# Last quarter of each FFN round moved one quarter step later in the product stages of a fused Macaron block

### Which function is being tuned?

```python
def ffn(x):                       # M = 64 channels, INNER = 16 units each
    s = x @ Win + bin_
    h = relu(s[..., None] * W1 + b1)
    g = einsum('btmh,mh->btm', h, W2) + b2
    return g @ Wout + bout
def attn(x):                      # 16 heads
    q, kk = x @ Wq + bq, x @ Wk + bk
    pooled_q = softmax-weighted sum of q over the sequence
    pooled_k = the same of kk * pooled_q
    return (pooled_k * q) @ Wt + bt + q
x = x + 0.5 * ffn(layernorm(x))
x = x + attn(layernorm(x))
x = x + 0.5 * ffn(layernorm(x))
```

### Which lines change?

The last quarter of a round (units 12 to 15) is summed in quarter b = 0 of the next step, behind products(k + 1, 0). Everything that used to come after it or reads its result moves one quarter step later on all engines: outputs, corrections and updates with x3, corrected and updated (late(k, b) gives the quarter that they belong to), projections from b = 1 to b = 2, variance1 and rescaled by one, ScalarE's ffn_out to the start of the next step behind ln_exp and one square, its squares of updated blocks, row and the squares of loaded blocks by about one. moments, scaled, ffn_in, inner and inner_act keep their places. The second sequence gets an eleventh step, which holds only the last block's outputs. The list `units` follows the same order. No operation is added or removed.

```diff
--- before
+++ after
@@ -193,7 +193,7 @@
     def n_steps(si):
-        return NT + lag + 3 if joined(si) else NT + 2
+        return NT + lag + 3 if joined(si) else NT + 3
@@ -275,6 +275,10 @@
+    def late(k, b):
+        return (k, b - 1) if b > 0 else (k - 1, 3)
...
@@ -774,24 +779,25 @@
         def phase_c(si):
             for k in range(n_steps(si)):
                 f = step_round.get((si, k))
-                x = k - lag - 2 if joined(si) and 0 <= k - lag - 2 < NT else None
+                before = step_round.get((si, k - 1))
                 for b in range(4):
                     if k < NT:
                         products(si, k, b)
                     if b > 0 and f is not None:
                         ffn_sum(f, 4 * b - 4, 4 * b)
-                    if 0 <= k - 2 < NT:
-                        outputs(si, k - 2, b)
-                    if x is not None:
-                        if b == 0:
-                            corrections(si, x)
-                        updates(si, x, b)
+                    if b == 0 and before is not None:
+                        ffn_sum(before, 12, FI)
+                    j, jb = late(k, b)
+                    if 0 <= j - 2 < NT:
+                        outputs(si, j - 2, jb)
+                    if joined(si) and 0 <= j - lag - 2 < NT:
+                        if jb == 0:
+                            corrections(si, j - lag - 2)
+                        updates(si, j - lag - 2, jb)
                     if b == 0 and f is not None:
                         ffn_in(f)
-                    if b == 1 and (si, "p", k - lag, 0) in unit_no:
+                    if b == 2 and (si, "p", k - lag, 0) in unit_no:
                         projections(si, k)
-                if f is not None:
-                    ffn_sum(f, 12, FI)
@@ -1264,19 +1269,21 @@
-                    if 0 <= k - 2 < NT:
-                        x3(k - 2, b)
-                    if xt is not None:
-                        if b == 0:
+                    j, jb = late(k, b)
+                    if 0 <= j - 2 < NT:
+                        x3(j - 2, jb)
+                    if joined(si) and 0 <= j - lag - 2 < NT:
+                        xt = j - lag - 2
+                        if jb == 0:
                             corrected(si + 1, xt, pair("w", xt, 0)[0])
-                        updated(si + 1, xt, b, pair("x", xt, b))
-                    if b == 0 and rt is not None:
+                        updated(si + 1, xt, jb, pair("x", xt, jb))
+                    if b == 1 and rt is not None:
                         variance1(si + 1, rt)
-                    if b == 1 and pt is not None:
+                    if b == 2 and pt is not None:
                         projected(si + 1, pt, pair("p", pt, 0)[0])
                     if f is not None:
                         inner(f, 4 * b, 4 * b + 4)
-                    if b == 1 and rt is not None:
+                    if b == 2 and rt is not None:
                         rescaled(si + 1, rt)
@@ -1446,39 +1453,48 @@
+                before = step_round.get((si, k - 1))
...
                 if rt is not None:
-                    sq_x1(rt, 3)
+                    sq_x1(rt, 2)
+                if before is not None:
+                    for p in rounds[before]:
+                        if p[0] == "c":
+                            e.wait_ge(S["p_o"], 8 * (si * NT + p[2]))
+                            ffn_out(p, go_s, kapc_s)
+                        else:
+                            t = p[2]
+                            e.wait_ge(S["p_mm"], 8 * (si * NT + t + 1))
+                            ffn_out(p, gte_s[0:64, t * TT:(t + 1) * TT], kapc_s)
                 if k < NT:
                     sq_x2(k, 0)
                 if f is not None:
                     ffn_in(f)
                     inner_act(f, 3)
                 if rt is not None:
+                    sq_x1(rt, 3)
                     inverse1(si + 1, rt)
-                if xt is not None:
-                    sq_x1(xt, 0)
                 if k < NT:
                     sq_x2(k, 1)
+                if f is not None:
+                    inner_act(f, 7)
+                if pt is not None:
+                    sq_x0(pt, 0)
+                    sq_x0(pt, 1)
                 if rt is not None:
                     i = unit_no[si, "p", k - lag, 0]
                     row(si + 1, rt, pb[2 * (i % 2) + 1])
-                if f is not None:
-                    inner_act(f, 7)
                 if xt is not None:
-                    sq_x1(xt, 1)
-                if pt is not None:
-                    sq_x0(pt, 0)
-                    sq_x0(pt, 1)
+                    sq_x1(xt, 0)
                 if k < NT:
                     sq_x2(k, 2)
                 if f is not None:
                     inner_act(f, 11)
                 if xt is not None:
-                    sq_x1(xt, 2)
+                    sq_x1(xt, 1)
...
```

More of the change, by code:

```diff
@@ L284, in build_in @@
                     units[si].append(("m", k, b))
-                if 0 <= k - 2 < NT:
-                    units[si].append(("o", k - 2, b))
-                if joined(si) and 0 <= k - lag - 2 < NT:
-                    if b == 0:
-                        units[si].append(("w", k - lag - 2, 0))
-                    units[si].append(("x", k - lag - 2, b))
-                if joined(si) and b == 1 and (0 <= k - lag < NT or 0 <= k - lag - 3 < NT):
+                j, jb = late(k, b)
+                if 0 <= j - 2 < NT:
+                    units[si].append(("o", j - 2, jb))
+                if joined(si) and 0 <= j - lag - 2 < NT:
+                    if jb == 0:
+                        units[si].append(("w", j - lag - 2, 0))
+                    units[si].append(("x", j - lag - 2, jb))
+                if joined(si) and b == 2 and (0 <= k - lag < NT or 0 <= k - lag - 3 < NT):
                     units[si].append(("p", k - lag, 0))
@@ L1255, in phase_c @@
                 ft = a_ffn(si, k)
-                xt = k - lag - 2 if joined(si) and 0 <= k - lag - 2 < NT else None
                 rt = k - lag - 3 if joined(si) and 0 <= k - lag - 3 < NT else None
@@ L1488, in phase_c @@
                     sq_x2(k, 3)
-                if f is not None:
-                    for p in rounds[f]:
-                        if p[0] == "c":
-                            e.wait_ge(S["p_o"], 8 * (si * NT + p[2]))
-                            ffn_out(p, go_s, kapc_s)
-                        else:
-                            t = p[2]
-                            e.wait_ge(S["p_mm"], 8 * (si * NT + t + 1))
-                            ffn_out(p, gte_s[0:64, t * TT:(t + 1) * TT], kapc_s)
         phase_a()
```

### Where does the old version spend its time?

The page is one execution under the profiler, slowest core; times in us unless marked ns, Lnnn a source line. Parts: engine busy times, 40 slices in busy tenths (PEclk is TensorE's granted clock), DMA queues, the critical chain, the costliest instruction groups (busy, mean ns, idle before and its releaser), DMA issues.

```text
span 947.6 us, 16007 instructions; the slowest of 8 cores (944.6 to 947.6 us)
## 1 busy us (share of the span) xinstructions
PE 710.8 (75%) x5006; PEld 337.9 (36%) x5006; DVE 528.3 (56%) x1364; ACT 395.6 (42%) x774; POOL 32.4 (3%) x50
## 2 busy tenths in 40 slices
PE   1367777745679998898889666536679989888884
PEld 1344435212234444444334223113234444444431
DVE  3465786753432356667766766553342455666665
ACT  0755886350202143455665566741111243333331
POOL 1100000000000000000000001000000000000000
PEclk9976887556579999999898765555579999999995
DMA  8999700833500635886646557804400002222224
GB/s 220 136 192 169 118 1 1 137 42 80 99 1 1 89 65 140 153 171 144 128 115 134 135 133 140 150 1 95 84 0 1 1 1 90 89 90 90 90 90 178
DMA packets 30551, 89.91 MB, mean 95 GB/s; under 512 B 3778, under 2 KB 4034, under 8 KB 28804
## 3 DMA queue, kind: packets, MB, share of 16 engines
q0 software_dynamic: 18736, 44.37, 31.5%
q1 hardware_dynamic: 11732, 44.50, 12.7%
HBM read 97.58 MB, written 35.65 MB: 141 GB/s over the span
## 4 chain that ended last, share of the span: by engine, by line
PE 64%; DVE 18%; issue 10%; ACT 5%; DMA 3%; DVEq 1%; ACTq 0%; POOL 0%; POOLq 0%
PE pb L711 25%; PE pb L475 8%; PE pb L681 5%; DVE xN_s L991 5%; PE pb L729 3%; PE pb L720 3%; DVE hbuf_s L919 3%; DMA wxt_s<-woutT_l 3%; PE pb L573 2%; DVE r_s L1248 2%; PE pb L714 2%; PE pb L665 2%; ACT junk_s L1308 2%; PE pb L602 1%; PE pb L760 1%
## 5 line engine op out<-in xcount | busy, mean ns | idle before, releaser
L1308 ACT ACTIVATE junk_s<-xN_s 128x1024 bf16<-128x1024 bf16 x192 | 202.5, 1054 | 189.2 <-DVE xN_s L1183 164.9
L711 PE MATMUL pb<-m_s,xT_s 128*128 128x512 bf16 x1024 | 265.0, 388 | 0.6 <-DVE r_s L1248 0.6
L1183 DVE SCALAR_TENSOR_TENSOR xN_s<-pb,stat_r,xN_s 128x512 bf16<-128x512 f32 x128 | 96.1, 751 | 123.7 <-PE pb L720 123.5
L475 PE MATMUL pb<-hbuf_s,w2d_s 128*128 128x256 bf16 (+1 forms) x432 | 103.1, 327 | 62.4 <-DVE hbuf_s L919 60.9
L711 PEld LDWEIGHTS pb<-m_s,xT_s 128*128 128x128 bf16 x1024 | 98.3, 99 | 124.2 <-issue 20.2
L919 DVE TENSOR_SCALAR hbuf_s<-sT_s,inner_s,nb_s 128x256 bf16<-128x256 bf16 (+1 forms) x356 | 102.9, 356 | 10.2 <-ACT sT_s L1326 9.9
L714 PE MATMUL pb<-m_s,xT_s 128*128 128x66 bf16 x512 | 99.0, 193 | 0.0
L1248 DVE TENSOR_TENSOR r_s<-pb,xN_s 128x512 f32<-128x512 f32 x128 | 82.1, 685 | 20.3 <-PE pb L729 20.1
L991 DVE TENSOR_TENSOR xN_s<-pb,xN_s 128x512 bf16<-128x512 f32 x128 | 82.4, 685 | 13.2 <-PE pb L737 8.9
L475 PEld LDWEIGHTS pb<-hbuf_s,w2d_s 128*128 128x128 bf16 x432 | 42.7, 99 | 121.4 <-issue 110.1
L1333 ACT ACTIVATE hbuf_s<-sT_s,inner_s 128x256 bf16<-128x256 bf16 (+1 forms) x76 | 49.3, 649 | 36.3 <-PE pb L475 33.3
(11 more groups left out here) (207 smaller groups left out, 706.2 us busy)
## 6 DMA issues: line engine op xcount, KB each, us to landing
out<-r_s SPq DMA_DIRECT2D x64, 512.0 KB, 2.7
xN_s<-xN POOLq DMA_DIRECT2D x8, 1024.0 KB, 22.9
xT_s<-xT POOLq DMA_DIRECT2D x8, 1024.0 KB, 14.0
xN_s<-xN POOLq DMA_DIRECT2D x16, 512.0 KB, 7.4
r_s<-wqT_l SPq DMA_DIRECT2D x1, 4096.0 KB, 19.8
r_s<-wkT_l POOLq DMA_DIRECT2D x2, 2048.0 KB, 31.4
r_s<-wq_l POOLq DMA_DIRECT2D x2, 2048.0 KB, 16.8
m_s<-wk_l POOLq DMA_DIRECT2D x2, 2048.0 KB, 19.1
```

What stands on the lines that cost most here:

```text
L475: e.matmul(pb[7][:, ffn_cols(f)], w2d_s[:, unit_par(f, u), :], h_slot(f, u), start=(u == 0), stop=(u == FI - 1)).then_inc(S["p_dg"], 1)
L711: e.matmul(out[:], xT_s[:, k, c, blk(b)], m_s[:, c, half(v)], start=(c == 0), stop=False)
L1183: e.scalar_tensor_tensor(out=xN_s[:, nb, half(v)], in0=banks[v][:], scalar=stats["r1"][:, nb:nb + 1], in1=xN_s[:, nb, half(v)], op0=ALU.mu ...
L1308: e.activation(out=junk_s[:], in_=xN_s[:, nb, :], func=AF.Square, bias=0.0, scale=1.0, accum_out=stats[key][:, nb:nb + 1]).then_inc(S[name ...
```

### How long did it take before?

| | |
|---|---|
| median of 3 runs | 949.36 us (948.98 to 950.5) |
| the profiled execution's own time | 949.12 us |
| its span, slowest of 8 cores | 947.6 us (others from 944.6) |
| TensorE busy | 710.8 us, 75% |
| VectorE busy | 528.3 us, 56% |
| ScalarE busy | 395.6 us, 42% |
| mean granted TensorE clock | 0.816 of full |
| phase C of sequence 0 | 314.6 to 630.4 us |
| phase C of sequence 1 | 737.5 to 947.6 us |

### Did it help?

The kernel now needs 3.3% less time.

The changed kernel takes 918.5 us (median of four runs, 917.85 to 918.87) against 949.4 us for the kernel before (four runs, 948.98 to 950.5): the ratio is 0.9672, with a 95% interval of 0.9655 to 0.9689. A second series on another chip gave 918.7 us and 0.9677 (0.9664 to 0.9691). The profiled execution took 918.14 us, with a span of 916.5.

What follows compares the result with a forecast made beforehand. Product steps were taken as bound by TensorE plus short waits, steps without products by a TensorE, VectorE, ScalarE round trip. Terms -13.0 - 12.9 - 5 + 5 + 0.4 = -25.5 from 949.36 gave 924 us, range 913 to 938.

Steps and rivals of the forecast that it cites:

- Second sequence, -13.0: Second sequence's product steps: last quarter's sum covered by products, 2.3 us per boundary for k = 2 to 6, 1.5 at k = 1.
- First sequence, -12.9: First sequence's product steps: waits and slow sums go at boundaries 1 to 6, 1.5 to 2.3 us each.
- boundaries 5 and 6: First sequence, VectorE behind: wait 2.31 and slow sum 0.83, together 3.1; worked through as 2.3 us gained each.
- Clock, -5: Product steps: five falls of granted clock, 1.73 us lost in one; three of five come back, between 0 and 8.5 us.
- Steps without products, +5: First sequence, k = 8 to 13: no cover and ScalarE's order make them 5 us longer, ends 0 and +10.
- End, +0.4: End of the kernel: go_s waits for two outputs matmuls behind the last sum, 0.4 us longer.
- The phase between: From first sequence's last row to second sequence's products: the prediction's sum has no term for it.
- Queues, 0: POOL's and SP's DMA queues: moved loads and output DMAs cost 0; without ScalarE's cover up to 3 us twice.
- (a): Waits go but clock falls stay, or first sequence's full steps keep half their gain; 5 to 8 less, 930; chance 0.25.
- (b): Steps without products: round trip gives more back, 16 us lost for 5, so 935; chance 0.12.
- (c): Wait only changes place: line 462 waits what line 475 waited; time within 2 us, 949; chance 0.03.
- (d): Slower: near-gapless matmuls on all eight cores lower the granted clock; 998 us; chance 0.03.

Runs made afterwards that it cites:

- Experiment 1: Changed order in the second sequence only, the first as in the kernel before: 934.29 us, ratio 0.9848.
- Experiment 2: Changed order in the first sequence only, the second as in the kernel before: 931.68 us, ratio 0.9820.
- experiment 5: Kernel before plus twelve unused 256-column matmuls ahead of the last quarter in ten rounds holding only the second FFN: 944.12 us, ratio 0.9944.
- experiment 3: Kernel before with only the last quarter's sum and ScalarE's evictions moved behind products(k + 1, 0); outputs, corrections, updates, projections stay: 927.14 us, ratio 0.9773.
- experiment 9: Changed kernel, old order in steps without products, the moved quarter's outputs and updates caught up inside step 7: 917.75 us, ratio 0.9669.
- experiment 7: Changed kernel with ScalarE's old order (inner_act(7) before square and inverse1, squares later) in steps without products only: 917.85 us, ratio 0.9665.
- experiment 10: Kernel before with only ScalarE's order changed, ln_exp ahead of the evictions (ffn_out): 947.77 us, ratio 0.9983.
- experiment 4: Changed kernel with ScalarE's evictions (ffn_out) exchanged to stand ahead of ln_exp and one square: 971.01 us, ratio 1.0233.

### Why was the prediction right, and where it was not?

**Second sequence, -13.0.** Measured -15.3 for its products, of which 1.7 is the clock's fall at 799.35, which no longer comes. The rest, -13.6, is right by mechanism and by size: 21.55 us per step for 21.5 forecast, 0.36 of waiting for 0.35. Experiment 1 shows the same 15.3 us with the first sequence untouched.

**First sequence, -12.9: right by mechanism, too large.** Measured -20.2, and more of it is clock than the slow groups of line 711 show. In the kernel before the granted clock stands at 0.50 for 20.5 us of this stage (376.1 to 379.5, 403.4 to 406.8, 461.4 to 464.8, 471.7 to 475.1, 495.6 to 502.4). The last of these stretches, in the view of the earlier trace rows:

```profile
495.57:502.39 6.82, 5.96 (x15) 2.16 (x16) 3.75 (x19) 3.71 (x10) 1.16 (x2) 0.50 0.82 165
```

TensorE is busy for 19.0 of the 20.5 us, and half of that, 9.5 us, is my estimate of what the lower clock cost. Core 1 of the same execution bears it out: it has fewer falls, 4.9 us by the same count, and its stage is 207.2 us long for 211.4. So about -10.7 is left for the waits and the slow sums behind them, where -12.9 was forecast; TensorE's waits in this stage fall from 19.3 to 9.9 us. Two parts were mis-sized. At boundaries 5 and 6 the slow sum (1.86 for 1.03) was counted whole as a gain of the cover, but both lie in stretches at 0.50; the one at 430.81, behind a wait of 1.65 us at full clock, takes 1.24. And line 467 waits more than the forecast 0.35 at several boundaries (0.90, 1.11, 0.88), 4.6 us in all for 3.7 before. A full step takes 29.8 us, just outside the 30 to 32 that I had said. Experiment 2 shows the same stage alone.

**Clock, -5: the term that was mis-sized most.** Every fall went. By the estimate above that is -9.5 in the first sequence and -1.7 in the second, -11.2 in all, more than the 8.5 that the prediction had kept as the upper bound. It had priced a fall by one group of eight matmuls, had counted five of them, and had treated each as a draw on its own. The clock alone would put the time 6.2 us under the forecast; that it came out only 5.5 under it is in part luck, since the waits of the first sequence gave 2.2 less than forecast and smaller terms went either way. Why no fall is left is in part shown. The changed order leaves only waits of 1.34 us or less in the product stages (the longest are line 467's), and experiment 5 shows that where the wait is filled no fall comes. That the falls of the full steps go by the same cause is not shown by it, since its filler is not there; experiment 3, which keeps waits of 1.3 us and more in front of outputs, keeps three falls in the first sequence, which fits, but has none in the second, with waits of 1.3 us as well. And short waits are no guarantee: experiment 9 has a fall with none above 0.47 us in the 10 us ahead of it.

**Steps without products, +5.** Measured +4.2 (3.6 to 4.3 over the cores, against the slowest core before): the size was right, the cause was named wrong in part. At k = 8 the four distances are 7.8, 6.4, 7.5 and 5.9, 27.6 us in all, for 7.7, 6.8, 8.1 and 4.8, 27.4, in the forecast. But I had spread the term over all steps and laid about half of it on ScalarE's order, and neither is so: by experiment 7 that order is worth under 1 us, and the table at experiment 9 has 4.8 us ahead of the first row and -0.6 behind it. Experiment 3 has no give-back, so it is tied to the moved outputs and updates, and experiment 9 shows which: the one quarter of them that the products no longer cover. Taken back among them, the first row comes 20.7 us after the last products, for 20.2 before, and part of the price appears in the product stage instead.

The lower clock has a hand in this stage too. In the kernel before its mean over the stage is 0.60 on seven cores, which take 103.3 us, and 0.55 on core 1, which takes 105.0; in the changed kernel it is 0.55 on every core. So up to 1.7 of the 4.2 us may be clock, which no run separates; ahead of the first row, where core 1 took 0.6 us more than the others, it can be only a small part of the 4.8. It also accounts for at least half of the 1.2 us by which experiment 9 is longer than the kernel before from the first row to the last: from the second row to the third both it and core 1 of the kernel before have a granted clock of 0.50 and take 21.2 us, where the other cores of the kernel before have 0.59 and take 20.6.

**End, +0.4.** Measured +0.9. The cause is open. Experiments 3 and 10 leave outputs where they were and end after 31.7 and 31.9 us all the same: with ScalarE's evictions behind ln_exp, line 729 waits 3.0 us for go_s behind the last products, where it waited 1.3. In the changed kernel outputs stand later and that wait is not there. Experiment 9, with outputs and evictions both back in the old order, ends after 30.9.

**The phase between, from the last row to the second sequence's products, 0.** Measured -1.0. It has no instruction of the change. Between cores of one and the same execution of the kernel before it differs by as much (106.9 on core 1, 108.2 on the slowest), so I count it as none of the change's.

**Queues, 0.** No wait of line 716 for a load appears in either stage.

Of the rivals, (a) is the one that the runs turn down most clearly: no fall stays. (b) was too dear: 4.2 and 0.9 us, not 16. (c), the wait that only changes place, did not come, but experiment 4 shows how near it was: with two groups of ScalarE's instructions exchanged, the wait does change its place, to line 467, and grows, and the time ends 22 us above that of the kernel before. The prediction read the place of ln_exp as a gain in one boundary; it is the condition on which the whole gain rests. (d) failed: 96 us with 93.5 of work stay at granted clock 1.00 on all eight cores. The rule of the Trainium skill, "TensorE: Matmul & The Clock Gate", section "Part 1: The HAM clock gate", on dense matmuls on three or more cores of a die, is not borne out by these rows either.

### What carries over to other kernels?

When work is moved to where another engine's result is surely ready, follow the chain on every engine that it passes: here the same matmul order gave 918 us or 971 us, by which of two groups came first in ScalarE's queue. A short wait of TensorE between dense stretches can cost twice, once as itself and once as lower clock behind it, so count both when pricing its removal, and price the clock by all the time that it stands low, not by one group of slow matmuls. A pipeline made one quarter deeper has to be emptied somewhere without cover; here that took about 5 of 35 us, part of it perhaps by the lower clock, and moving it did not help.

### What was not expected of the hardware?

Work added to TensorE made the kernel faster: twelve unused matmuls of 1.48 us in each of ten waits brought 5.5 us out of 949 (experiment 5). And the length of a wait does not settle whether the clock falls. In the second sequence waits of 1.58 us were followed by one fall in five boundaries (kernel before), and by none, one or two on different cores of one execution (experiment 10); waits of 2.5 us, at another place of the step, by three in six (experiment 4). A doubled quarter with no wait above 0.47 us was followed by a fall on all eight cores (experiment 9). What decides it these runs do not show.
